# Layer 0's opening: the order of three weight products, and where the edge columns are computed

**Trace summary.** How to read it: one execution, slowest core, us unless ns; L and a number is a source line. 1 busy time by engine, 2 the same in 40 slices (tenths; PEclk the granted TensorE clock), 3 DMA queues, 4 the chain that set the end, 5 groups by cost and what they waited for, 6 DMA issues and landing times.

```text
span 313.9 us, 4755 instructions; the slowest of 8 cores (309.4 to 313.9 us)
## 1 busy us (share of the span) xinstructions
PE 301.2 (96%) x1652; PEld 256.7 (82%) x1652; DVE 223.4 (71%) x633; ACT 126.1 (40%) x266; POOL 89.7 (29%) x95
## 2 busy tenths in 40 slices
PE   8979999999999999999999999999999999999990
PEld 4658788888878888888878888889889898999990
DVE  3695557886668666678797324687787878799885
ACT  4460123433344254445632215555323434346443
POOL 3372011221033005953490006343012221211111
PEclk9968999999999999999999999999999999999996
DMA  7999584130500500313334000000000000001113
GB/s 169 283 341 240 91 177 142 67 101 2 135 0 2 134 2 1 79 55 75 101 95 136 0 0 2 0 0 2 1 1 2 0 2 0 1 2 35 53 52 131
DMA packets 13139, 21.29 MB, mean 68 GB/s; under 512 B 2359, under 2 KB 3127, under 8 KB 13116
## 3 DMA queue, kind: packets, MB, share of 16 engines
q1 hardware_dynamic: 13104, 20.98, 24.8%
q10 hardware_dynamic: 12, 0.01, 0.0%
HBM read 18.89 MB, written 2.10 MB: 67 GB/s over the span
## 4 chain that ended last, share of the span: by engine, by line
PE 88%; DVE 5%; DMA 3%; ACT 1%; issue 1%; SPq 1%; DVEq 0%
PE bank L421 52%; PE bank L439 10%; PE bank L654 7%; PE bank L411 6%; PE bank L431 4%; PE bank L629 3%; DMA raw<-in_L_gnn_Wk_dram 3%; PE bank L677 2%; DVE blocks L1073 1%; DVE rw_row L1209 1%; ACT xs L833 1%; PE bank L678 1%; DVE xs L1377 0%; PE bank L523 0%; SPq L274 0%
## 5 line engine op out<-in xcount | busy, mean ns | idle before, releaser
L819 ACT ACTIVATE nodes<-bank 128x512 fp32r<-128x512 f32 x48 | 28.6, 598 | 89.2 <-PE bank L421 75.4
L1065 DVE TENSOR_TENSOR nodes<-bank,nodes 128x512 fp32r<-128x512 f32 x48 | 33.1, 691 | 43.7 <-ACT nodes L819 43.3
L364 POOL TENSOR_TENSOR cols<-cols 128x1 f32<-128x1 f32 x32 | 18.4, 577 | 110.1 <-DVE cols L1085 110.1
L421 PE MATMUL bank<-w_hop_q_v_qk,featT 128*128 128x320 f32 (+1 forms) x264 | 49.8, 338 | 0.0
L421 PE MATMUL bank<-w_gcn_v,featT 128*128 128x512 f32 x192 | 47.7, 397 | 0.0
L421 PE MATMUL bank<-w_hop_edge_gcn,featT 128*128 128x512 f32 (+3 forms) x264 | 45.2, 322 | 0.0
L421 PEld LDWEIGHTS bank<-w_hop_q_v_qk,featT 128*128 128x128 f32 x264 | 41.9, 188 | 3.3
L421 PEld LDWEIGHTS bank<-w_hop_edge_gcn,featT 128*128 128x128 f32 x264 | 38.5, 189 | 4.7
L421 PEld LDWEIGHTS bank<-w_gcn_v,featT 128*128 128x128 f32 x192 | 35.6, 188 | 8.1
L833 ACT ACTIVATE xs<-xs,cols 128x512 f32<-128x512 f32 (+1 forms) x32 | 25.3, 804 | 19.2 <-DVE cols L1090 19.2
L359 POOL TENSOR_TENSOR w_hop_q_v_qk<-raw,w_hop_q_v_qk 128x512 fp32r<-128x512 f32 x12 | 16.2, 1375 | 36.3 <-ACT w_hop_q_v_qk L819 36.3
(11 more groups left out here) (143 smaller groups left out, 503.9 us busy)
## 6 DMA issues: line engine op xcount, KB each, us to landing
raw<-in_L_gnn_Wk_dram SPq DMA_DIRECT2D x12, 256.0 KB, 8.9
raw<-in_L_gnn_W_dram SPq DMA_DIRECT2D x12, 256.0 KB, 6.5
xT_raw<-in_xT_dram SPq DMA_DIRECT2D x8, 256.0 KB, 4.4
xs<-in_x_dram SPq DMA_DIRECT2D x8, 256.0 KB, 8.7
out_dram<-xs SPq DMA_DIRECT2D x7, 256.0 KB, 2.0
raw<-in_L_gnn_Wv_dram SPq DMA_DIRECT2D x4, 256.0 KB, 8.9
raw<-in_L_gnn_Wq_w_dram SPq DMA_DIRECT2D x4, 256.0 KB, 4.1
raw<-in_L_gnn_Wk_w_dram SPq DMA_DIRECT2D x4, 256.0 KB, 4.2
```

The source lines that it names most:

```text
L364: nc.gpsimd.tensor_tensor(rstd[layer][p], var_eps[layer][p], minus_half, ALU.pow) \
L421: last = mm(dst, featT[:, p % IN_FLIGHT, a, c, :], w[:, b, c, cols], start=c == 0 and i == 0, stop=stop and c == C - 1 and i == 2)
L819: return nc.scalar.activation(dst, src, ACT.Copy)
L1065: ve.tensor_tensor(dst, src, high.bitcast(F32), ALU.subtract).then_inc(done, 1)
```

**Old kernel.**

| what | value |
|---|---|
| time, median of 3 runs | 314.73 us (313.2 to 316.61) |
| the profiled execution's own time | 315.91 us |
| its span (slowest core; all cores 309.4 to 313.9) | 313.9 us |
| TensorE busy (matmul) | 301.2 us, 96% of the span |
| VectorE / ScalarE / GpSimd busy | 71% / 40% / 29% |
| share of TensorE in the chain that ended last | 88% |
| granted TensorE clock, slowest core, mean | 0.98 |

**Reference program.**

```python
def _L0_gnn_ref(X, A, Wv, bv, aw, ab, Wk, bk):
    d = Wv.shape[1]
    Xw = X @ Wv + bv
    sj = Xw @ aw[:d, 0]
    si = Xw @ aw[d:, 0]
    e = leaky_relu(sj[:, None, :] + si[:, :, None] + ab[0], negative_slope=0.2)
    alpha_matrix = A * exp(e)
    transition = alpha_matrix / (sum(alpha_matrix, axis=-1, keepdims=True) + 1e-12)
    H = zeros(X.shape[:-1] + (d,))
    Xk = X
    for k in range(Wk.shape[0]):
        H = H + Xk @ Wk[k] + bk[k]
        Xk = einsum('bij,bjd->bid', transition, Xk)
    return relu(H)
```

**Change tried.** The weights are loaded and used in the order hop 1, hop 2 with the edge weight (`Wv`), hop 0. The low part of hop 1's weight is now VectorE's, that of hop 2's GpSimd's. For pairs 0 and 1 the edge columns are computed inside hop 2's product, in two parts of 256 and 258 columns, as for the later pairs; the separate product of two columns (`edge_scores`) is gone. The edge weight is split per chunk by ScalarE instead of once by VectorE. VectorE adds no sums for the edge constant; TensorE accumulates the three terms. Some operands move to other PSUM banks, and `edge_broadcast(1)` and `turn_trans(1)` stand later in TensorE's order. The diff, with most unchanged lines left out:

```diff
--- before
+++ after
@@ -144,9 +144,21 @@
...
         hop1_ps, hop0_ps = bank[2:4], bank[4:6]
-        first_y2_ps, first_s_ps = bank[0:2], (bank[7][:, P:P + EDGE_COLS], bank[0][:, 0:EDGE_COLS])
-        aw_ps, edge_const_ps, bias_hop_ps = (bank[7], bank[6]), bank[4][:, 0:1], bank[5]
-        edge_bc_ps, trans0T_ps = bank[6][:, 0:N], bank[7][:, 0:P]
+        second_y2_parts = ((bank[6][:, BANK - LEAD:BANK], slice(0, LEAD)),
+                           (bank[7][:, 0:D - LEAD + EDGE_COLS], slice(LEAD, D + EDGE_COLS)))
+        second_s_ps = bank[7][:, D - LEAD:D - LEAD + EDGE_COLS]
+        aw_ps, bias_hop_ps, edge_const_ps = bank[4:6], bank[6], bank[7][:, 0:1]
+
+        def edge_bc_ps(p):
+            return bank[0][:, 0:N] if p == 0 else bank[6][:, 0:N]
+
+        def trans0T_ps(p):
+            return bank[1][:, 0:P] if p == 0 else bank[7][:, 0:P]
+
+        def y2_sources(p):
+            if p != 1:
+                return ((y2_ps, slice(0, D)),)
+            return tuple((ps[:, 0:LEAD], slice(cols.start, cols.start + LEAD)) for ps, cols in second_y2_parts)
...
@@ -201,13 +213,13 @@
...
-        HOP2, HOP1, EDGE, HOP0, GCN1, GCN2, GCN3, Q2, K2, KT2, V2, V3 = range(12)
-        matrices = [(Wk0[2], 0, slot0), (Wk0[1], 1, slot1), (Wv0, 2, None), (Wk0[0], 3, slot2), (W1, 1, slot3),
+        HOP1, EDGE, HOP2, HOP0, GCN1, GCN2, GCN3, Q2, K2, KT2, V2, V3 = range(12)
+        matrices = [(Wk0[1], 1, slot1), (Wv0, 2, None), (Wk0[2], 0, slot0), (Wk0[0], 3, slot2), (W1, 1, slot3),
                     (W2, 0, slot4), (W3, 1, slot0), (Wq2, 0, slot1), (Wk2, 1, slot2), (Wk2T, 1, None),
...
-        splits = [HOP2, HOP1, HOP0, GCN1, GCN2, GCN3, Q2, K2, V3, V2]
-        lows_dve = [(HOP2, c) for c in range(C)]
+        splits = [HOP1, HOP2, HOP0, GCN1, GCN2, GCN3, Q2, K2, V3, V2]
+        lows_dve = [(HOP1, c) for c in range(C)]
         lows_pool = [(m, c) for m in splits[1:] for c in range(C)]
...
@@ -289,13 +301,13 @@
             load_xT(0)
-            load_chunk(HOP2, 0)
+            load_chunk(HOP1, 0)
             load_xT(1)
             for c in range(1, C):
+                load_chunk(HOP1, c)
+            for c in range(C):
+                load_chunk(EDGE, c)
                 load_chunk(HOP2, c)
-            for c in range(C):
-                load_chunk(HOP1, c)
-                load_chunk(EDGE, c)
             load(HOP0)
...
@@ -364,7 +376,7 @@
...
-            for m in (HOP1, HOP0):
+            for m in (HOP2, HOP0):
                 for c in range(C):
...
@@ -427,9 +439,10 @@
...
                         before_chunk(c, p)
-                        for i, (a, b) in enumerate(PASSES):
-                            last = mm(dsts[p], featT[:, p, a, c, :], w[:, b, c, 0:D], start=c == 0 and i == 0,
-                                      stop=stop and c == C - 1 and i == 2)
+                        for dst, cols in dsts[p]:
+                            for i, (a, b) in enumerate(PASSES):
+                                last = mm(dst, featT[:, p, a, c, :], w[:, b, c, cols], start=c == 0 and i == 0,
+                                          stop=stop and c == C - 1 and i == 2)
                         if stop and c == C - 1:
...
@@ -450,7 +463,10 @@
...
                 pe.wait_ge(s["edge_sums"], 1)
-                mm(edge_const_ps, ones[0:1, :], sums[0:1, 3:4], start=True, stop=True).then_inc(s["rows_mm"], 1)
+                mm(edge_const_ps, ones[0:1, :], sums[0:1, 1:2], start=True, stop=False)
+                mm(edge_const_ps, ones[0:1, :], sums[0:1, 2:3], start=False, stop=False)
+                mm(edge_const_ps, ones[0:1, :], edge_rows[0:1, 3 * D:3 * D + 1], start=False, stop=True) \
+                    .then_inc(s["rows_mm"], 1)
...
@@ -460,30 +476,34 @@
...
+            def first_hop1():
+
+                def arrived(c, p):
+                    if p == 0:
+                        if c == C - 1:
+                            sum_hop_biases()
+                            broadcast_edge_const()
+                        wait_split(pe, HOP1, c)
+                    if c == 0:
+                        wait_x0T(p)
+
+                both_times([((ps, slice(0, D)),) for ps in hop1_ps], w_hop1, arrived, stop=False)
+
             def first_hop2():
-
                 def arrived(c, p):
...
                         wait_split(pe, HOP2, c)
-                    if c == 0:
-                        wait_x0T(p)
-
-                both_times(first_y2_ps, w_hop2, arrived)
-
-            def first_hop1():
-                def arrived(c, p):
-                    if p == 0:
-                        wait_split(pe, HOP1, c)
-
-                both_times(hop1_ps, w_hop1, arrived, stop=False)
+                        pe.wait_ge(s["edge_weights"], c + 1)
+                    elif c == 0:
+                        pe.wait_ge(s["rows_out"], 2)
+
+                both_times((y2_parts, second_y2_parts), w_hop2, arrived)
...
                     pe.wait_ge(s["y2_lo"], p)
-                    if p == 2:
-                        pe.wait_ge(s["edge_i"], 2)
                 else:
...
@@ -503,24 +523,20 @@
...
-            def edge_scores(p):
-
-                pe.wait_ge(s["edge_weights"], 1)
-                wait(pe, s["y2_lo"], p)
-                rows_times(first_s_ps[p], p, slot0, slice(D, D + EDGE_COLS)).then_inc(s["s_mm"], 1)
-
             def edge_broadcast(p):
...
                 wait(pe, s["edge_sum"], p)
+                if p < 2:
+                    pe.wait_ge(s["y2_lo"], p + 1)
                 if p == PAIRS - 1:
                     pe.wait_ge(s["feat_lo"], 1)
-                mm(edge_bc_ps, same_graph[:], diag[:, p, :], start=True, stop=True).then_inc(s["edge_bc_mm"], 1)
+                mm(edge_bc_ps(p), same_graph[:], diag[:, p, :], start=True, stop=True).then_inc(s["edge_bc_mm"], 1)
...
                 wait(pe, s["trans0T_lo"], p)
-                nc.tensor.transpose(trans0T_ps, blocks[p % 2][:], ident[:]).then_inc(s["trans0T_mm"], 1)
+                nc.tensor.transpose(trans0T_ps(p), blocks[p % 2][:], ident[:]).then_inc(s["trans0T_mm"], 1)
...
@@ -547,31 +563,31 @@
...
             for _ in range(WARM_UP):
-                nc.tensor.transpose(trans0T_ps, ident[:], ident[:])
+                nc.tensor.transpose(trans0T_ps(1), ident[:], ident[:])
             broadcast_edge_vectors()
+            first_hop1()
             first_hop2()
-            broadcast_edge_const()
-            sum_hop_biases()
-            first_hop1()
-            edge_scores(0)
-            edge_scores(1)
-            edge_broadcast(0)
...
                     if c == 0:
-                        pe.wait_ge(s["rows_out"], 2)
-                    elif c == HALF:
-                        edge_broadcast(1)
+                        pe.wait_ge(s["edge_weights"], C)
+                    elif c == 1:
+                        edge_broadcast(0)
                     elif c == C - 1:
...
-            both_times(hop0_ps, w_hop0, hop0_arrived, stop=False)
+            both_times([((ps, slice(0, D)),) for ps in hop0_ps], w_hop0, hop0_arrived, stop=False)
             for p in range(PAIRS - 2):
                 mix_hop1(p)
-                turn_trans(p + 1)
-                hop2(p + 2)
+                if p == 0:
+                    edge_broadcast(1)
+                    hop2(2)
+                    turn_trans(1)
+                else:
+                    turn_trans(p + 1)
+                    hop2(p + 2)
                 if p + 3 == PAIRS:
...
@@ -842,7 +858,12 @@
...
             def y2_high(p):
-                high(nodes[p % 2][:, H], first_y2_ps[p] if p < 2 else y2_ps, s["hop2_mm"], p + 1, s["y2_hi"])
+                act.wait_ge(s["hop2_mm"], p + 1)
+                if p < 2:
+                    act.wait_ge(s["edge_i"], p + 1)
+                for src, cols in y2_sources(p):
+                    last = copy(nodes[p % 2][:, H, cols], src)
+                last.then_inc(s["y2_hi"], 1)
...
@@ -853,10 +874,21 @@
...
             def trans_high(p):
-                high(blocksT[p % 2][:, H], trans0T_ps, s["trans0T_mm"], p + 1, s["trans0T_hi"])
+                high(blocksT[p % 2][:, H], trans0T_ps(p), s["trans0T_mm"], p + 1, s["trans0T_hi"])
...
                 high(feat(q, H), chunks(feat_ps[q % IN_FLIGHT]), s["turn1_mm"], q + 1, s["feat_hi"])
+
+            def edge_split(c):
+
+                act.wait_ge(s["edge_raw"], 2 * c + 2)
+                high = w_edge[:, H, c, :]
+                copy(high, edge_raw[:, c, :]).then_inc(s["edge_hi"], 1)
+                act.wait_ge(s["edge_hi"], c + 1)
+                for a in range(EDGE_COLS):
+                    last = nc.scalar.activation(w_edge[:, L, c, a:a + 1], high[:, a:a + 1].bitcast(F32), ACT.Identity,
+                                                bias=edge_raw[:, c, a:a + 1], scale=-1.0)
+                last.then_inc(s["edge_weights"], 1)
...
@@ -866,18 +898,21 @@
...
             x0T_high(0)
-            high_chunk(HOP2, 0)
+            high_chunk(HOP1, 0)
             x0T_high(1)
```

(74 more changed lines are left out.)

**Outcome.** The edit saved 1.3% of the run time.

| | before | after |
|---|---|---|
| time, median of 4 runs | 314.65 us (313.2 to 316.61) | 310.9 us (310.73 to 311.9) |
| ratio to before | 1 | 0.9868, 95% interval 0.9831 to 0.9904 |
| the profiled execution: time, span of the slowest core | 315.91 us, 313.9 us | 310.73 us, 308.6 us |
| mean of the eight spans | 311.8 us | 307.1 us |
| granted clock, mean of a core | 0.980 to 0.990 | 0.992 to 0.996 |

The kernel became 3.75 us faster by the medians, 1.3%.

A forecast was written before the change was run, and what follows sets the result against it. TensorE was taken to set the time where the change acts. Gains of 2.34, 2.73 and 2.4 us sum to 7.5 us; with 1.5 us given back, 6 us survive: 308.8 us, range 306.0 to 312.3.

The forecast's parts named there:

- Step 1: Opening, before the second product: TensorE's idle time for VectorE's small sums for the edge constant goes, 2.34 us gained.
- Step 2: Opening, pairs 0 and 1: the edge columns ride in hop 2's product, so their own 2.73 us go.
- Step 3: Second product of the opening, 8.66 us at clock 0.50 after idle time: clock expected to stay up, 2.4 us gained.
- Step 4: Hop 2's last chunk waits for the last edge chunk (VectorE reductions, ScalarE's split); with a partial clock dip, 1.5 us given back.
- The rival: All eight VectorE reductions take 1.67 us beside GpSimd; hop 2 ends about 7 us late, half clock returns: 317 us.

**Why the prediction was right in its direction and too large in its size.**

Measured: 314.65 us before, 310.9 us after, ratio 0.9868 (0.9831 to 0.9904). The prediction said 308.8 us, 306.0 to 312.3, and faster by over 1% at 0.80. It held the time, but forecast 5.9 us of gain where 3.75 us came, and two of its terms were read from a core that was not typical.

**The main cause.** Before, the two edge columns of pairs 0 and 1 were a product of their own, 24 matmuls of two columns. It took 2.7 us of TensorE's time, and on seven of eight cores the granted clock fell to 0.50 (1.2 GHz) during it or behind it, for some 3 us and more of hop 0's product. The change computes these columns inside hop 2's wide product, and the clock stays at 1.00 on all cores. With the 24 two-column matmuls alone put back into the changed kernel the half clock returned on all four cores of the profiled execution whose clock was otherwise full, and the way from the second dense product to the first mix took 16.3 us instead of 12.85 (16.63 before the change). With 24 matmuls of 256 columns in their place it took 14.5 us at full clock. And in the old order, with the edge product merely widened to 256 columns, the kernel took 0.9929 (0.9904 to 0.9954) of the time of before: 2.2 us, so roughly half of the whole gain comes from the clock alone. The link is strong but not without exception: with only the edge constant changed in the old order, one of four such cores kept its clock behind the two-column matmuls, and so did core 0 of the kernel before, whose clock had fallen and recovered already. What decides it is not shown.

**Step 1, the wait for the edge constant (2.34 us expected): this step failed.** The wait stood on the critical path of the one core whose rows were read. On the other cores of the same execution it was 0 to 0.51 us. With the new edge constant alone in the old order the kernel took 1.0016 (0.9985 to 1.0046) of the time of before, and in the changed kernel the second dense product begins only 0.14 us earlier in the mean of the cores. On the cores that began it late, the first product had waited for its first chunks: on core 2 ScalarE began the second weight chunk at 9.33 us, after waiting 1.30 us for its transfer, TensorE went on at 10.83 us, and that core, not core 0, is the slowest after the change.

**Step 2, the edge product's own time (2.73 us expected): right.** 24 matmuls of two columns put back took 2.6 us from their start to the next product's start on two cores, and 2.8 and 3.0 us on two others, where the clock fell within them.

**Step 3, the clock (2.4 us expected): the low clock went, as forecast, but on seven cores it had another cause, and it was worth less.** The prediction read the 0.50 in hop 1's product of core 0, took the idle time ahead of it for the reason, and expected it to go. On core 0 hop 1's product took 8.66 us where it took 5.86 us at full clock elsewhere, but on seven of eight cores the low clock came later, during or after the two-column product. There hop 0's first 12 matmuls took 4.4 to 4.6 us on six cores, where they take 3.04 us at full clock. Widening the edge product in the old order shortened the opening by 1.5 us in the mean, although the wide product is 0.3 us longer: the term was worth 1.5 to 1.8 us. That the change, made against an idle time, also removed what lowered the clock on the other seven cores was luck for the prediction. Idle time can lead to the same loss: with the edge product cut to one matmul a pair in the old order, TensorE waited instead, 0.7 to 2.7 us in all, and four cores of eight still fell to half clock. After the change it waited 0.4 to 1.1 us and none fell.

The Trainium skill, on its page "TensorE: Matmul & The Clock Gate", in "What's actually happening", tells of a gate with a half and a full rate that follows how busy the engine has been. The trace agrees with the two rates: 0.50 and 1.00 are the levels seen on the cores read here. In the same page's "HAM oscillation — how this bites in real kernels" the gate falls while the engine waits for data. The trace shows a fall after such waiting too, on core 0 of the kernel before, which had idled 2.34 us. It also shows one behind a stretch that is recorded as busy throughout, filled with two-column matmuls.

**Step 4, what is given back (1.5 us expected for the edge weight's chain and a partial clock dip): smaller, and from another cause.** There was no dip, and hop 2's product took 5.91 or 5.92 us on seven cores, so it did not wait for the edge weight there; on core 5, with gaps of up to 0.3 us, it took 6.46 us. TensorE waited 0.4 to 1.1 us inside hop 0's product for the low part of y2, because VectorE's 64-column scalings, 0.26 us each in a quiet stretch of before, took 0.70 and 1.26 us beside GpSimd's weight subtractions (core 1).

**The rival, all eight reductions of the edge weight slowed by GpSimd, 317 us: it did not happen.** It rested on one reduction of 1.67 us beside GpSimd. That reduction read both its inputs from SBUF. The eight reductions of the edge weight read one from PSUM, and they took 0.69 us in the changed kernel also beside GpSimd. The kernel before had shown this already: its first such reduction on core 0, at 17.29 us, took 0.67 us while GpSimd was subtracting. The Trainium skill's page "SBUF — State Buffer", in "Who interferes with whom", says that a VectorE instruction with at most one SBUF input, outside the two-port modes, does not contend with GpSimd; the trace agrees with its 0.69 us. The same section counts `tensor_scalar`, the kind of VectorE's scalings, among the operations that can use both port pairs, and calls the shared pair an exclusive lock held for a whole instruction. The trace of core 1 agrees with such a lock: GpSimd's four subtractions from 19.80 us take 5.03 us, so by quarters they end near 22.32 and 23.57 us, and VectorE's two scalings end at 22.40 and 23.64 us.

**The sum in size.** From the second dense product to the first mix 3.78 us, earlier start 0.14 us, idle time at the second transposition 0.5 us: 4.44 us in the mean of the cores at the third pair, and 4.6 us in the mean of the spans. The last part came from the moved transposition, which the prediction had not priced. The medians show 3.75 us, with an interval of 3.0 to 5.3 us. That the expected 5.9 us did not come is mainly step 1: 2.3 us that only core 0 could gain, where 0.14 us came in the mean. The clock gave 0.6 to 0.9 us less than expected; against that the waits took about 0.6 us less than was given back, and the moved transposition added its 0.5 us.

**What to carry to other kernels.**

Look at the same rows on all cores before pricing a wait or a clock dip: the slowest core of one execution may owe its place to chance, and the next core sets the time once its wait is gone. A matmul of two columns took 0.11 us here, one of 256 columns 0.12 us, and many narrow ones in a row cost the clock of the dense work behind them on most cores; append such columns to a wide product, and if that can't be done, measure whether making the product wider is cheaper than leaving it narrow, as it was here. When a product is removed, check which waits it was covering.

**What the hardware showed that was not expected.**

- 24 matmuls of two columns, recorded as fully busy, were followed by a granted clock of 0.50 with no idle time between (core 2 of the kernel before; all four cores read when they were put back into the kernel after); 24 of 256 columns in the same place took 0.3 us longer and kept 1.00. In the old order twelve 512-column matmuls then took 4.60 us behind the narrow and 3.04 us behind the wide ones.
- With the 256-column product added, six cores needed 14.53 to 14.55 us from the second dense product to the first mix, though they had started it up to 1.9 us apart: once the clock holds and nothing is waited for, the opening has no spread of its own.
- A 64-column scaling on VectorE took 0.26 us alone and up to 1.26 us beside GpSimd, ending within 0.1 us of one of GpSimd's instructions.
